# A selection array for decay rows replaced by a broadcast identity column, and an expert's scale and bias moved into the copy of the transposed token tile

**Profile.** How to read it: one execution, slowest core, us unless ns; L and a number is a source line. 1 busy time by engine, 2 the same in 40 slices (tenths; PEclk the granted TensorE clock), 3 DMA queues, 4 the chain that set the end, 5 groups by cost and what they waited for, 6 DMA issues and landing times.

```text
span 343.9 us, 8068 instructions
## 1 busy us (share of the span) xinstructions
PE 249.2 (72%) x2150; PEld 226.4 (66%) x2151; DVE 258.0 (75%) x1025; ACT 207.9 (60%) x735; POOL 182.1 (53%) x265
## 2 busy tenths in 40 slices
PE   1306267499666336999999998735999998999960
PEld 0105156477545325899888888525999998989960
DVE  6999999458899940158999999988128787878770
ACT  1126677189799963357877776554237776767620
POOL 8936665097487000015688888888103544545451
PEclk9855555589999955699999999955559999999995
DMA  7540000000000330000001721312221333233300
GB/s 199 111 140 0 1 0 2 0 1 3 0 0 2 86 160 2 2 2 0 34 34 66 242 97 66 106 49 91 82 78 41 108 93 99 80 100 85 101 30 0
DMA packets 15861, 20.57 MB, mean 60 GB/s; under 512 B 3264, under 2 KB 13764, under 8 KB 15568
## 3 DMA queue, kind: packets, MB, share of 16 engines
q1 hardware_dynamic: 13040, 13.77, 14.0%
q0 software_dynamic: 2784, 6.37, 5.3%
HBM read 12.56 MB, written 8.01 MB: 60 GB/s over the span
## 4 chain that ended last, share of the span: by engine, by line
DVE 46%; PE 25%; issue 11%; ACT 7%; DMA 4%; DVEq 3%; SPq 1%; POOL 1%; ACTq 0%
DVE h_all L865 7%; PE bank L1481 4%; DVE h_all L1223 4%; DVE work L997 3%; DVE work L1001 3%; DVE h_all L1251 2%; PE bank L1356 2%; PE bank L1321 2%; DVE h_all L1244 2%; DVE ring L1042 2%; DMA x_all<-x 2%; DVEq L1223 2%; PE bank L1440 2%; PE bank L1558 2%; DVE h_all L1233 2%
## 5 line engine op out<-in xcount | busy, mean ns | idle before, releaser
L586 POOL DMA_INDIRECT out<-h_all,vb_all x39 | 38.2, 980 | 55.6 <-DVE h_all L1244 54.1
L1568 PE MATMUL bank<-m_all,h_all 128*128 x312 | 42.0, 278 | 2.6 <-issue 1.8
L1558 PE MATMUL bank<-vb_all,rk_all 128*128 128x128 f32 x312 | 42.9, 283 | 0.2 <-ACT vb_all L809 0.2
L1568 PEld LDWEIGHTS bank<-m_all,h_all 128*128 128x128 f32 x312 | 38.0, 192 | 4.3 <-issue 4.3
L1558 PEld LDWEIGHTS bank<-vb_all,rk_all 128*128 128x128 f32 x312 | 39.5, 199 | 0.6 <-ACT vb_all L809 0.6
L1223 DVE TENSOR_SCALAR h_all<-bank,c 128x128 f32<-128x128 f32 x78 | 23.8, 346 | 18.3 <-PE bank L1558 13.0
L569 POOL DMA_INDIRECT bucket<-work,slot_i x32 | 31.7, 992 | 7.6 <-issue 5.7
L804 ACT ACTIVATE rk_all<-rkT_all,ln_g_sb 128x512 f32 x39 | 28.0, 723 | 8.3 <-issue 8.3
L552 POOL TENSOR_TENSOR ring<-ring,mods 128x256 f32<-128x256 f32 x16 | 11.6, 725 | 39.6 <-DVE ring L1042 39.6
L815 ACT ACTIVATE h_all<-bank,c 128x128 f32<-128x128 f32 x78 | 24.3, 364 | 7.2 <-issue 3.8
L1025 DVE TENSOR_TENSOR ring<-vb_all,bank 128x256 f32<-128x256 f32 x16 | 6.6, 413 | 24.9 <-PE bank L1440 24.6
(11 more groups left out here) (252 smaller groups left out, 893.8 us busy)
## 6 DMA issues: line engine op xcount, KB each, us to landing
vb_all<-bucket SPq DMA_DIRECT2D x39, 130.0 KB, 2.1
x_all<-x SPq DMA_DIRECT2D x8, 256.0 KB, 5.6
rkT_all<-w_t SPq DMA_DIRECT2D x1, 2048.0 KB, 7.7
m_all<-w_t SPq DMA_DIRECT2D x1, 2048.0 KB, 8.6
bucket<-blank SPq DMA_DIRECT2D x1, 1040.0 KB, 5.2
out<-h_all,vb_all POOLq DMA_INDIRECT x39, 2.4
bucket<-work,slot_i POOLq DMA_INDIRECT x32, 2.6
h_all<-b SPq DMA_DIRECT2D x1, 512.0 KB, 3.8
```

Of the source, the lines that this page charges most:

```text
L586: pool.indirect_dma_start(out=out_rows, out_offset=bass.IndirectOffsetOnAxis(ap=tile_rows[u][:, COL_ID:COL_ID + 1].bitcast(U32), axis=0), ...
L1558: ins = pe.matmul(bank[2 + 2 * half + u % 2][:, at * P:(at + 1) * P], w1_tile[:, u % 4, c * P:(c + 1) * P], zT[u % 2], start=True, stop=True)
L1568: ins = pe.matmul(bank[6 + u % 2][:, 0:D], hidT[u % 2][:, c * P:(c + 1) * P], w2_rows[:, c * D:][:, bass.ds(e, D)], start=(c == 0), stop=( ...
```

**Starting point.**

| what | value |
|---|---|
| median of three runs | 345.85 us |
| the profiled execution's own time, its span | 345.66 us, 343.9 us |
| busy, share of the span: PE, DVE, ACT, POOL | 72%, 75%, 60%, 53% |
| chain that ended last: DVE, PE, issue, ACT | 46%, 25%, 11%, 7% |
| in it, DVE L865; PE L1481 | 7%; 4% |
| DVE busy between 10 and 60 us | 9.89, 9.86, 9.93, 10.00, 9.23 of each 10 us |
| busy between 260 and 265 us: PE, DVE, ACT | 5.00, 3.71, 3.66 us |
| TensorE clock granted, 230 to 252, 252 to 256, 256 to 260 us | 0.50, 0.50, 0.97 of full |
| load of an expert tile (L422), issue to landing | 2.1 us |
| ACT copy of the transposed tile (L809), 39 times | 276 ns; idle ahead of it 22.9 us, 22.4 of it for PE L1550 |

**Task.**

```python
h = _layernorm(x) * (1 + ca) + sa
# attention, per chunk: dec = cumsum(decay)
L_mask = exp(where(lower, dec[..., :, None] - dec[..., None, :], -inf))
M = (wk_beta @ wk.T) * L_mask          # strictly lower
A = inverse(eye + M)                   # then a scan over the chunks
...
x = x + ga * attention(h)
h = _layernorm(x) * (1 + cb) + sb
# expert e = argmax(h @ centroids.T), alpha = sigmoid(that affinity)
z  = _layernorm(h, ln_g[e], ln_b[e])   # norm * ln_g[e] + ln_b[e]
ye = h + relu(z @ w1[e].T + b1[e]) @ w2[e].T + b2[e]
out = x + gb * (alpha * ye + (1 - alpha) * h)
```

**Patch.**

`sel` (96 x 4096, one clearing and three passes of affine_select) is replaced by `ident3` (96 x 32), of which one column is read as a 96 x 128 weight with stride zero. `x64_t` gets memory of its own, and its corner is cleared at the start. ln_g and ln_b are applied as scale and bias of the ACT copy of the transposed tile; the w1 copy is plain; the 64 matmuls of `c1_of`, the DVE addition and the waits on them are gone, and `hidden` reads b1.

```diff
--- before.py
+++ after.py
@@ -95,9 +95,9 @@
         attnT_all = sb("attnT_all", [P, NT, D])
         y_cmp = sb("y_cmp", [P, NT, Q])
         x_cmp = sb("x_cmp", [P, NT, Q])
-        sel_x64 = sb("sel_x64", [P, NT * P], BF16)
-        sel = sel_x64[0:3 * Q, :]
-        x64_t = sel_x64[0:64, :].bitcast(F32).rearrange("p (t c) -> p t c", t=NT)
+        x64_sb = sb("x64_sb", [64, NT, 64])
+        x64_t = x64_sb[:]
+        ident3 = sb("ident3", [3 * Q, Q], BF16)
         work = sb("work", [P, RING * B * ROW])
         m_blk = work[:, 0:1024].rearrange("p (j i) -> p j i", j=Q)
         x_blk = work[:, 1024:2048].rearrange("p (i c) -> p i c", i=Q)
@@ -170,7 +170,6 @@
         ln_g_sb = sb("ln_g_sb", [P, E])
         ln_b_sb = sb("ln_b_sb", [P, E])
         b1_sb = sb("b1_sb", [P, E * FC])
-        c1 = sb("c1", [P, E * FC])
         st = sb("st", [P, 8, 6])
         mv = sb("mv", [P, NT, 2])
         rstd = sb("rstd", [P, NT])
@@ -306,8 +305,6 @@
         s_ids = sem("row_ids_placed")
         s_sc = [sem(f"rows_slot{r}_scattered") for r in range(RING)]
         s_blank = sem("blank_rows_written")
-        s_c1p = sem("c1_in_psum")
-        s_c1 = sem("c1_done")
         s_w1t = sem("tile_w1_copied")
         s_b2 = sem("b2_rows_loaded")
         s_sched = sem("schedule_done")
@@ -450,7 +447,7 @@
                       allow_small_or_imprecise_dtypes=True).then_inc(s_const, 1)
             pool.memset(ones[:], 1.0).then_inc(s_const, 1)
             pool.memset(mask_ul[:], 0.0).then_inc(s_const, 1)
-            pool.memset(sel, 0.0).then_inc(s_const, 1)
+            pool.memset(ident3[:], 0.0).then_inc(s_const, 1)
             pool.memset(ones_bf[:], 1.0).then_inc(s_const, 1)
             pool.memset(blank[:], 0.0).then_inc(s_const, 1)
             pool.memset(hot3[:, 0, 0, :], 0.0).then_inc(s_const, 1)
@@ -479,12 +476,12 @@
 
             pool.memset(blank[:, COL_ID:COL_ID + 1].bitcast(I32), N_TOK).then_inc(s_const, 1)
 
-            sel_v = sel.rearrange("k (t q) -> k t q", t=NT)
             for part in range(2):
-                link(pool.affine_select(out=sel_v, in_=sel_v, compare_op=ALU.not_equal, fill=1.0, base=-Q * part,
-                                        pattern=[[-1, NT], [0, P]], channel_multiplier=1))
-            pool.affine_select(out=sel_v, in_=sel_v, compare_op=ALU.not_equal, fill=1.0, base=-2 * Q,
-                               pattern=[[-1, NT], [0, P]], channel_multiplier=1).then_inc(s_const, 1)
+                link(pool.affine_select(out=ident3[:], in_=ident3[:], compare_op=ALU.not_equal, fill=1.0,
+                                        base=-Q * part, pattern=[[-1, Q]], channel_multiplier=1))
+            pool.affine_select(out=ident3[:], in_=ident3[:], compare_op=ALU.not_equal, fill=1.0, base=-2 * Q,
+                               pattern=[[-1, Q]], channel_multiplier=1).then_inc(s_const, 1)
+            pool.memset(x64_t[0:Q, :, Q:64], 0.0).then_inc(s_yzero, 1)
 
             def mod_rows(m):
                 return mods[:, m, :, :].unsqueeze(1).to_broadcast([P, 2, B, D])
@@ -523,8 +520,6 @@
             pool.memset(y_all[:], 0.0).then_inc(s_yzero, 1)
             diagonal_blocks(2, range(8, 12))
             diagonal_blocks(3, range(12, LAST_DIAG))
-            pool.wait_ge(s_pc, NCH)
-            pool.memset(x64_t[0:Q, :, Q:64], 0.0).then_inc(s_yzero, 1)
 
             pool.wait_ge(s_xinit, 1)
             for j in range(COLS[2], Q - 1):
@@ -801,44 +796,43 @@
 
             def w1_copy(u, e):
 
-                act.activation(w1_tile[:, u % 4, :], w1_flat[:, bass.ds(e, F)], ACT.Copy,
-                               scale=ln_g_sb[:, bass.ds(e // F, 1)]).then_inc(s_w1t, 1)
-
-            def zT_copy(k, u):
+                act.activation(w1_tile[:, u % 4, :], w1_flat[:, bass.ds(e, F)], ACT.Copy).then_inc(s_w1t, 1)
+
+            def zT_copy(k, u, e):
                 act.wait_ge(s_zTp, k + 1)
-                act.activation(zT[u % 2], bank[u % 2][:, 0:P], ACT.Copy).then_inc(s_zT, 1)
+                act.activation(zT[u % 2], bank[u % 2][:, 0:P], ACT.Identity, bias=ln_b_sb[:, bass.ds(e // F, 1)],
+                               scale=ln_g_sb[:, bass.ds(e // F, 1)]).then_inc(s_zT, 1)
 
             def hidden(k, u, e):
 
                 act.wait_ge(s_hp, k + 1)
                 for c in range(FC // 2, FC):
                     ins = act.activation(hidT[u % 2][:, c * P:(c + 1) * P], bank[4 + u % 2][:, (c - FC // 2) * P:][:, 0:P],
-                                         ACT.Relu, bias=c1[:, c:][:, bass.ds(e // P, 1)])
+                                         ACT.Relu, bias=b1_sb[:, c:][:, bass.ds(e // P, 1)])
                 ins.then_inc(s_hT, 1)
 
             ex = Experts(act, 0)
             for k in range(3):
                 w1_copy(k, ex.at(k))
             for k in range(2):
-                zT_copy(k, k)
-            act.wait_ge(s_c1, 1)
+                zT_copy(k, k, ex.at(k))
             for k in range(UNROLL):
                 hidden(k, k, ex.at(k))
                 w1_copy(k + 3, ex.at(k + 3))
-                zT_copy(k + 2, k + 2)
+                zT_copy(k + 2, k + 2, ex.at(k + 2))
             with act.Fori(UNROLL, K_LOOP, UNROLL) as i:
                 ex = Experts(act, i // UNROLL)
                 for u in range(UNROLL):
                     hidden(i + u, u, ex.at(u))
                     w1_copy(u + 3, ex.at(u + 3))
-                    zT_copy(i + (u + 2), u + 2)
+                    zT_copy(i + (u + 2), u + 2, ex.at(u + 2))
             ex = Experts(act, K_LOOP // UNROLL)
             for k in range(K_LOOP, NK):
                 hidden(k, k, ex.at(k - K_LOOP))
                 if k + 3 < NK:
                     w1_copy(k + 3, ex.at(k + 3 - K_LOOP))
                 if k + 2 < NK:
-                    zT_copy(k + 2, k + 2)
+                    zT_copy(k + 2, k + 2, ex.at(k + 2 - K_LOOP))
 
         @block.vector
         def _(dve):
@@ -1207,9 +1201,6 @@
             dve.tensor_copy(sched_i[:, 40:40 + N_WORDS], kk[:, 2, 0:N_WORDS]).then_inc(s_sched, 1)
             dve.wait_ge(s_sched, 1)
 
-            dve.wait_ge(s_c1p, E)
-            dve.tensor_tensor(c1[:], bank[7][:, 0:E * FC], b1_sb[:], ALU.add).then_inc(s_c1, 1)
-            dve.wait_ge(s_c1, 1)
             dve.wait_ge(s_b2, 16)
 
 
@@ -1221,7 +1212,7 @@
                 dve.wait_ge(s_hp, k + 1)
                 for c in range(FC // 2):
                     ins = dve.tensor_scalar(hidT[u % 2][:, c * P:(c + 1) * P], bank[2 + u % 2][:, c * P:(c + 1) * P],
-                                            c1[:, c:][:, bass.ds(e // P, 1)], 0.0, ALU.add, ALU.max)
+                                            b1_sb[:, c:][:, bass.ds(e // P, 1)], 0.0, ALU.add, ALU.max)
                 ins.then_inc(s_hid, 1)
 
             def gate_and_bias(k, u, e, first=False):
@@ -1346,7 +1337,7 @@
                 for b in range(B):
                     t = 2 * n + b
                     dst = bank[4 + q][:, 2 * P * b:2 * P * (b + 1)]
-                    pe.matmul(dst.rearrange("p (h w) -> p h w", h=2), sel[:, t * P:(t + 1) * P],
+                    pe.matmul(dst.rearrange("p (h w) -> p h w", h=2), ident3[:, t:t + 1].to_broadcast([3 * Q, P]),
                               dec_t[:].unsqueeze(1).to_broadcast([3 * Q, 2, P]), start=True, stop=False)
                     ins = pe.matmul(dst, ident_bf[:], mask_ul[:], start=False, stop=True)
                 ins.then_inc(s_pc, 1)
@@ -1473,14 +1464,6 @@
                 for b in range(B):
                     ins = pe.transpose(bank[3][:, b * P:(b + 1) * P], h2[:, n % 3, b, :], ident[:])
                 ins.then_inc(s_h2Tp, 1)
-
-            def c1_of(e):
-
-                for c in range(FC):
-                    col = e * FC + c
-                    ins = pe.matmul(bank[7][:, col:col + 1], w1_sb[:, e, c * P:(c + 1) * P], ln_b_sb[:, e:e + 1],
-                                    start=True, stop=True)
-                ins.then_inc(s_c1p, 1)
 
             def aff_of(n):
                 pe.wait_ge(s_h2T, n + 1)
@@ -1534,9 +1517,6 @@
             pe.wait_ge(s_row, NCH)
             pe.matmul(bank[4][:, 4 * E:5 * E], ones_bf[:], hot3[:, NCH % 2, 0, :], start=True, stop=False)
             pe.matmul(bank[4][:, 4 * E:5 * E], ident_bf[:], region_bf[:], start=False, stop=True).then_inc(s_total, 1)
-            pe.wait_ge(s_w1in, 16)
-            for e in range(E):
-                c1_of(e)
 
 
             pe.wait_ge(s_sched, 1)
```

**Forecast.** DVE, busy almost without a gap from 10 to 60 us, and c1's matmuls holding PE in the tail were taken to set the end: 345.9 - 6.7 - 3.5 + 0.7 = 336.4 us, range 333.8 to 340.0.

**Effect.** Run time went down by 2.5%.

| | before | after |
|---|---|---|
| median | 346.07 us (345.63 to 346.48, 4 runs) | 337.31 us (336.07 to 339.45, 4 runs) |
| ratio of the two, 95% interval | | 0.9745 (0.9696 to 0.9794) |
| span of the profiled execution | 343.9 us | 335.6 us |
| scaling after the first eight normalisations (L870 before, L864 after) starts | 21.31 us | 15.28 us |
| first load of an expert tile issued (L422 before, L419 after) | 245.13 us | 238.89 us |

The kernel became 8.8 us faster, predicted were 9.5. Read downwards, the table says where: 6.0 us by 15 us into the kernel, 6.2 when the first load is issued, 9.9 at the first expert matmul, and 1.6 of that given back before the end. That makes 8.3 us, as between the two profiled executions; the medians are 8.8 us apart.

What follows compares the result with a forecast made beforehand.

Steps and rivals of the forecast that it cites:

- The head: At the start, eight L865 without the selects take about 1.7 us instead of 8.42: 6.7 us gained.
- The gain is kept: DVE is busy almost without a gap from 10 to 60 us; its later work follows 6.7 us earlier.
- c1 (w1 @ ln_b for all experts) out of TensorE's way: In the tail, without c1's 64 matmuls, L1558 can start at about 248.8 instead of 252.35: 3.5 us gained.
- The clock: In the expert stage, it rises some 4 us into the expert matmuls, as long after their new start as before.
- The stride-zero weights: Stride-zero weight load, 32 times in a stage limited by PE: 0.2 us lost.
- The copy of the transposed tile: Expert tiles: two pointers add perhaps 0.1 to 0.2 us, against about 0.3 us of slack; 0.5 us in all.
- strongest way to slower: Copy with register-addressed scale and bias outgrows its slack: 39 tiles each 0.3 us longer (11.7 us), 347.4 us; slower 0.04.

Runs made afterwards that it cites:

- the half at the start alone: Kernel before with the 96 x 32 identity array for the selection array and the corner cleared early, expert stage unchanged: 339.81 us, ratio 0.9828.

**Why the prediction was right, and which term it mis-sized.**

The kernel went from 346.07 to 337.31 us, 8.8 us less; 9.5 were forecast. The main cause is that three selects over 96 x 4096 on GpSimd, 11.8 us of an engine that nobody waited for, had held back VectorE, which was busy almost without a gap from 10 to 60 us. Eight normalisations took 8.42 us beside the selects and 2.14 us without them. With this half of the change alone the kernel took 339.81 us, 6.4 us less than before. The mechanisms that were forecast are the ones that acted. The terms were off in both directions (the gain at the start 0.7 us too high, the cost of the copy 1.1 too low, two others 0.2 each), and part of the closeness of the sum is luck: by the traces it was 8.3 us.

**The head: 6.7 us forecast, 6.0 measured.** The prediction took VectorE's longest normalisation, 3846 ns, for a wait until a select ended. The trace of before shows it: one normalisation began at 12.96 us and lasted 3.12 us, while a select ended at 16.00; another began at 16.26 and lasted 3.85 us, while the next select ended at 20.02.

```profile
12.96 3.12 DVE L865 TENSOR_SCALAR h_all<-x_all,mv,rstd 128x128 f32<-128x128 f32 x1
16.26 3.85 DVE L865 TENSOR_SCALAR h_all<-x_all,mv,rstd 128x128 f32<-128x128 f32 x1
```

With three such selects put back into the kernel after, on memory that nothing reads yet, the wait came back (longest 3998 ns, 345.97 us in all); cut into eighths they made normalisations of 0.67 us, one for each piece. So it is the running instruction that is waited for, and neither a share of bandwidth nor the data. By the Trainium skill, "SBUF — State Buffer", section "SBUF: two separate sides", VectorE and GpSimd share a pair of ports, and where a VectorE instruction needs that pair, whichever of the two engines starts first holds it for its whole instruction while the other blocks fully. The pairs of select and normalisation in these traces agree with it. The forecast was 0.7 us too high for two reasons. Unhindered normalisations follow each other 0.26 us apart (2.14 for eight), not 0.21; the trace of before shows it already in the last five of the eight, which began 0.26 us apart between 20.02 and 21.05 us. And they began 0.27 us later, since VectorE waited there 1.71 us for the load of x. The second reason differs from one execution to another: with the half at the start alone the load came earlier, and the gain at this step was 6.7 us.

**The gain is kept: right.** The prediction had all later work of VectorE follow as much earlier. It was 6.0 us at 15 us into the kernel and 6.2 us when the load of the first expert tile was issued.

**c1 (w1 @ ln_b for all experts) out of TensorE's way: 3.5 us forecast, 3.7 measured.** 64 matmuls, 13.8 us of TensorE, stood ahead of the first transpose although the first tile could be there 4 us earlier. Only what lay behind the load counted, not the 13.8 us. From the issue of the first load to the first expert matmul it was 7.22 us before, 3.55 after, and 7.43 with the 64 matmuls put back as dead work; that kernel took 341.55 us. The clock did as forecast (a rise some 4 us into the expert matmuls): it was 0.50 of full in both kernels, and reached full speed 3.9 us after the first expert matmul in the kernel before and 4.1 us after it in the kernel after, though TensorE had been busy with c1 in one and idle for 9.4 us in the other. With c1 put back it took 4.5 us. The rows of one us in which it rose, before and after (busy us of PE, PEld, DVE, ACT, POOL, then the granted clock):

```profile
256.00:257.00 1.00, 1.00 (x10) 1.00 (x9) 0.52 (x2) 0.62 (x3) 0.00 (x0) 0.87 0.00 0
```

```profile
246.00:247.00 1.00, 1.00 (x9) 1.00 (x8) 0.58 (x3) 0.53 (x2) 0.00 (x0) 0.72 0.46 122
```

**The stride-zero weights: 0.2 us forecast, nothing measured.** The weight load takes 99 ns from the array and 99 ns from one column, 32 times, and both matmuls 274 ns.

**The copy of the transposed tile: 0.5 us forecast, 1.6 measured; this is the term that missed.** The prediction gave it 0.1 to 0.2 us more, against 0.3 us of slack, by which a steady tile would lose nothing; its 0.5 us was an allowance. The copy is 0.18 us longer (276 to 459 ns) and it also starts 0.17 us later, since the address of scale and bias is worked out in a register instruction of 93 ns that stands behind the wait for the transpose; the prediction had no term for that. Together that is 0.35 us, where the trace of before has room for about 0.26: the copy ended 0.59 us after the transpose's start, the weight load came at 0.90, and it needs 0.05 us behind the copy. The rest, about 0.08 us, made a steady tile 1.98 us instead of 1.90, and the expert stage, from its first matmul to the end, 93.2 us instead of 91.6. Of the 38 steps from one tile's transpose to the next 24 are steady in both kernels and lost 1.9 us together; the others, which are longer in either kernel, gave a little back. The longer copy alone fits in the slack: with scale and bias at a fixed address it still took 458 ns, but started at 0.31 us again, and the stage took 91.4 us. With a plain copy, which drops the register instruction too, it took 277 ns and the stage 91.7 us. The later start with a short copy was not run; by the sum, 0.17 us fits in 0.26. The Trainium skill, "ScalarE: Activation LUTs", section "What ACT_TABLE_LOAD costs", adds about 93 ns to an activation for each per-partition operand in place of an immediate. The rows agree: 183 ns more for two (the function also went from Copy to Identity), and the copy of w1, which lost its one, fell from 723 to 633 ns. No gain of time by the latter shows, as ACT waited for TensorE ahead of nearly every tile (20.0 us in all).

The prediction's strongest way to slower, 0.3 us more on each of 39 tiles because the copy outgrows its slack, was this same mechanism at four times its size.

**What to carry to other kernels.**

Set-up work on GpSimd isn't free because nobody waits for its result: look at the maxima of VectorE's durations, and where one equals a GpSimd instruction, count the gap as the price. Cutting that instruction up did not help here: with the selects in eighths the kernel still took 345.23 us in its one run. Work taken from the front of an in-order engine is worth only the time until the next thing that engine needs, here a load. Before an affine step is folded into a copy between two TensorE steps, take the slack from the copy's end to its consumer's start in one steady tile, and count both the longer instruction and the address arithmetic behind the wait; working out the address ahead of the wait would be the thing to try (it wasn't tried here).

**What the runs showed of the hardware that was not expected.**

A GpSimd instruction that only writes held up a very small VectorE operation. In the kernel before, clearing 96 x 4096 took 3.50 us, and a `tensor_scalar` over 128 x 2 beside it lasted 3.30 us; in the kernel after the same operation lasted 0.19 us. With the clearing and the selects put back on other memory it lasted 2.92 us and ended 0.03 us after the clearing. Its removal brought little, since VectorE then waited for x. The statistics over 128 x 128 were not slowed: eight took 1.64 us beside a select and 1.65 without.

```profile
2.14 3.50 POOL L453 MEMSET sel_x<- 96x4096 bf16 x1
2.82 3.30 DVE L886 TENSOR_SCALAR c_exp<-c_exp 128x2 f32<-128x2 f32 x1 [2.70 <-ACT c_exp L603]
```

```profile
2.80 0.19 DVE L880 TENSOR_SCALAR c_exp<-c_exp 128x2 f32<-128x2 f32 x1 [2.68 <-ACT c_exp L598]
```

TensorE's clock can dip in the same code in one execution and not in another. Between 84 and 88 us it stayed full in the profiled execution of the kernel after, and had a mean of 0.68 in that with c1's matmuls put back, whose code up to there is the same (columns: busy us of PE, PEld, DVE, ACT, POOL, then PEclk). From the first matmul on the decay rows to the last matmul ahead of the schedule it took 168.8 us in the first and 170.2 in the second. The kernel with the half at the start alone and the one with the plain copy show such a dip too (0.62 and 0.64) and took 169.9 and 170.1 us; the one with scale and bias at a fixed address shows none and took 169.0. That the difference is due to the dip alone is not shown. The spread of the kernel after over 3.4 us goes with the clock as well: its fastest run (336.07 us) had a mean granted clock of 0.842, its slowest (339.45) one of 0.823.

```profile
84.00:88.00 4.00, 2.99 (x25) 2.62 (x24) 3.64 (x7) 3.49 (x14) 0.00 (x0) 1.00 0.00 0
```

```profile
84.00:88.00 4.00, 3.04 (x16) 3.05 (x17) 3.73 (x8) 2.24 (x9) 0.31 (x2) 0.68 0.00 0
```
